# A token number written in a later router step, and expert rows loaded two neighbours to a partition

### Which function is being tuned?

```python
x = L0_attn_hidden_states                      # (8, 256, 256)
x = x + attention(layernorm(x))                # softmax(q k^T, causal) v, projection, bias
x = x + moe(layernorm(x))

def moe(h):                                    # h: 2048 tokens x 256
    probs = softmax(h @ router_weight.T)       # 64 experts
    top_v, top_i = lax.top_k(probs, 8)
    comb = zeros((2048, 64)).at[arange(2048)[:, None], top_i].add(top_v)
    for each expert e:
        gate, up = split(h @ w_gu[e].T, 2)     # 128 + 128
        out += comb[:, e][:, None] * ((silu(gate) * up) @ w_d[e].T)
```

### Which lines change?

On VectorE, the wait for `sent`, the write of the token number into `row_sb`, and the step of `token` to the next sequence move from the end of `add_up(b)` (turn b+1) to the end of `top(b)` (turn b+2); `add_up` gets one drain in their place. Apart from that, phase 2 loads `xt` with another pattern: partition p, tile a held row a*128+p, and now holds row 2p+a. A partition's two rows, 1284 bytes each, are then neighbours in DRAM. For an overflow unit (one tile) the pattern is the same as before. Each row carries its own token number, so the adds follow it.

```diff
+        def in_pairs(dram, r0, n):
+            return dram[bass.ds(r0, n * P), :].rearrange("(p a) n -> p a n", p=P)
...
-                sp.dma_start(xt[:, j, 0:nsub, :], rows_of(rows, r0, nsub)).then_inc(x_loaded[j], 16)
+                sp.dma_start(xt[:, j, 0:nsub, :], in_pairs(rows, r0, nsub)).then_inc(x_loaded[j], 16)
...
             def add_up(b):
...
                 v.tensor_tensor(x2[:, b % 2, :, :], psM[0][:].rearrange("p (t n) -> p t n", t=NT), xb[:, b % 2, :, :],
                                 ALU.add).then_inc(x2_ready, 1)
-                for t in range(NT):
-                    wait(dve, sent[b % 2][t], b // 2 * TOPK * 16)
-                v.tensor_copy(row_sb[:, b % 2, :, ID].bitcast(I32), token[:])
-                dve.drain()
-                v.tensor_scalar(token[:], token[:], float(S), None, ALU.add)
+                dve.drain()
...
             def top(b):
                 dve.wait_ge(logits_ready, b + 1)
                 wait(dve, exp_ready, b)
                 v.reduce_max(neg_top[:], psM[0][:, 0:NT * E].rearrange("p (t e) -> p t e", t=NT), AX.X,
                              negate=True).then_inc(top_ready, 1)
+                for t in range(NT):
+                    wait(dve, sent[b % 2][t], b // 2 * TOPK * 16)
+                v.tensor_copy(row_sb[:, b % 2, :, ID].bitcast(I32), token[:])
+                dve.drain()
+                v.tensor_scalar(token[:], token[:], float(S), None, ALU.add)
```

### Where does the old version spend its time?

One profiled execution on the slowest core, in us unless ns is written; L12 is line 12 of the kernel. 1 busy time (PEld: TensorE's weight loads), 2 busy tenths in 40 slices (PEclk: granted clock), 3 DMA queues, 4 the chain that ended last, 5 costly groups with the idle time before them and its releaser, 6 DMA issues.

```text
span 681.5 us, 12711 instructions
## 1 busy us (share of the span) xinstructions
PE 505.0 (74%) x3181; PEld 359.9 (53%) x3181; DVE 289.1 (42%) x910; ACT 278.2 (41%) x695; POOL 394.9 (58%) x336
## 2 busy tenths in 40 slices
PE   6899997795949488625798879797979878577700
PEld 3455654362616255312686767676757656456500
DVE  3577886684847477540132223222223222223300
ACT  2687885573737365210243334333334332122200
POOL 1201238264553764777187888878788878654630
PEclk9999999796969799956899989999999998797855
DMA  8914294729181755873599999999999999998767
GB/s 285 332 31 146 57 252 150 217 73 269 59 257 65 221 179 177 251 273 134 159 191 244 269 242 269 249 263 247 268 259 252 275 220 246 234 237 220 168 108 162
DMA packets 93373, 139.84 MB, mean 205 GB/s; under 512 B 9488, under 2 KB 77328, under 8 KB 92816
## 3 DMA queue, kind: packets, MB, share of 16 engines
q1 hardware_dynamic: 62416, 88.11, 41.8%
q0 software_dynamic: 28752, 45.30, 33.1%
q10 hardware_dynamic: 2160, 5.90, 2.6%
HBM read 70.07 MB, written 73.40 MB: 211 GB/s over the span
## 4 chain that ended last, share of the span: by engine, by line
DMA 29%; PE 21%; issue 18%; POOL 17%; DVE 7%; DVEq 2%; ACT 2%; SPq 1%; POOLq 1%; ACTq 0%
DMA acc<-y,xt 14%; POOL rows L504 7%; POOL acc L523 6%; DMA xt<-rows 6%; PE psS L919 5%; PE psS L1105 4%; DMA rows<-row_sb,slot_ix 4%; DMA out_dram<-y,xt 3%; PE psS L923 2%; DMA out_dram<-acc 2%; PE psS L937 2%; POOL out_dram L523 2%; PE psO L963 1%; PE psM L996 1%; PE psM L1096 1%
## 5 line engine op out<-in xcount | busy, mean ns | idle before, releaser
L523 POOL DMA_INDIRECT acc<-y,xt x114 | 176.9, 1552 | 62.1 <-issue 28.8
L1105 PE MATMUL psS<-xtT,w_sb 128*128 128x256 f32 (+1 forms) x712 | 156.1, 365 | 0.9 <-issue 0.4
L504 POOL DMA_INDIRECT rows<-row_sb,slot_ix x128 | 123.5, 965 | 54.6 <-issue 43.3
L1105 PEld LDWEIGHTS psS<-xtT,w_sb 128*128 128x128 f32 x712 | 123.0, 201 | 15.1 <-issue 3.8
L875 DVE TENSOR_TENSOR hid<-gate,psS 128x256 f32<-128x256 f32 (+1 forms) x89 | 34.1, 384 | 184.0 <-ACT gate L663 178.7
L558 ACT ACTIVATE probs<-psS,neg_max 128x128 f32<-128x128 f32 (+1 forms) x256 | 85.2, 441 | 54.5 <-DVE neg_max L692 54.2
L1096 PE MATMUL psM<-consts_sb,xt 128*128 128x128 f32 x306 | 53.5, 293 | 59.3 <-DMA xt<-rows 58.9
L919 PE MATMUL psS<-kbd,qT 64*128 64x512 f32 x192 | 58.0, 681 | 46.7 <-DVE pT L700 44.0
L648 ACT COPY xtT<-psM 128x512 f32<-128x512 f32 (+1 forms) x89 | 46.7, 526 | 107.6 <-PE psM L1096 106.5
L1096 PEld LDWEIGHTS psM<-consts_sb,xt 128*128 128x128 f32 x306 | 35.3, 146 | 86.9 <-DMA xt<-rows 60.3
L487 POOL TENSOR_TENSOR qk<-rot_a,rot_b 128x272 f32<-128x272 f32 x16 | 12.5, 778 | 113.7 <-DVE rot_b L724 113.6
(11 more groups left out here) (130 smaller groups left out, 603.4 us busy)
## 6 DMA issues: line engine op xcount, KB each, us to landing
w_sb<-wexpert SPq DMA_DIRECT2D x74, 384.0 KB, 5.3
rows<-zeros SPq DMA_DIRECT2D x64, 321.0 KB, 6.6
xt<-rows SPq DMA_DIRECT2D x64, 321.0 KB, 4.5
w_sb<-wexpert ACTq DMA_DIRECT2D x15, 384.0 KB, 5.6
acc<-zeros SPq DMA_DIRECT2D x18, 256.0 KB, 5.7
out_dram<-acc POOLq DMA_DIRECT2D x4, 1024.0 KB, 9.8
xt<-rows SPq DMA_DIRECT2D x25, 160.5 KB, 4.0
x_sb<-x SPq DMA_DIRECT2D x8, 256.0 KB, 3.9
```

Source lines behind the costliest of these rows:

```text
L504: nc.gpsimd.indirect_dma_start(rows, bass.IndirectOffsetOnAxis(ap=slot_ix[:, par, t, k:k + 1], axis=0), row_sb[:, par, t, :], None).then_i ...
L523: nc.gpsimd.indirect_dma_start(acc[ACC_OF[j]], bass.IndirectOffsetOnAxis(ap=xt[:, j, a, ID:ID + 1].bitcast(U32), axis=0), y[:, j, a, :], N ...
L1105: last = mm(psG[j % 2][:, gu * SLOTS:gu * SLOTS + nsub * P], w_sb[:, j, c * 2 * F + gu * F:c * 2 * F + (gu + 1) * F], xtT[:, j % 2, c, 0:n ...
```

### How fast was the old version?

| what | value |
|---|---|
| time, median of 3 runs | 684.71 us (679.4 to 686.52) |
| time of the profiled execution | 683.73 us |
| its span | 681.5 us |
| busy: PE, DVE, ACT, POOL | 74%, 42%, 41%, 58% |
| L504 POOL, rows<-row_sb (the sends) | x128, 965 ns each, 123.5 us busy |
| L523 POOL, acc<-y,xt (the adds, accumulators 1 and 2) | x114, 1552 ns each |
| L523 POOL, out_dram<-y,xt (the adds, accumulator 0) | x39, 1554 ns each |
| L1105 PE, psS<-xtT,w_sb (expert matmuls) | x712, 156.1 us busy |
| DMA issue xt<-rows, 321.0 KB | x64, 4.5 us from issue to landing |
| DMA issue w_sb<-wexpert, 384.0 KB | x74 (SyncE), 5.3 us |
| DMA packets, all | 93373 |

### What happened to the run time?

Change in run time: -5.1%.

The kernel went from 684.79 to 649.14 us (medians of four runs each; 646.66 to 650.88 after). The ratio is 0.9485, with a 95% interval of 0.943 to 0.954, so the change saves 5.1%.

The account below looks back on a forecast made before the run. VectorE's wait for landed sends was taken to bound phase 1, GpSimd's indirect adds phase 2. 684.7 - 31 (phase 1) - 2 (phase 2) = 651.7, say 652 us, with a range of 640 to 663.

Parts of the forecast that it names:

- The wait was on the path: Phase 1, VectorE in add_up: 33.6 us in five waits for landed sends hold up the copy of pT and PE's scores.
- The same wait, asked for a turn later: Router step of the next turn: the moved wait finds the sends landed, since ScalarE has waited for them there already.
- The new turn length: Phase 1: four turns should shrink from about 37.5 us to about 30.
- 31 us for phase 1: Phase 1: saving taken from the moved wait, 31 us of the 33.6 us that VectorE waits.
- The discount for the fifth wait: Tail of phase 1: the fifth wait may return in part as ScalarE's own, so 31 of 33.6 us taken.
- The 2 us for phase 2: Phase 2: paired loads, 8192 packets fewer, shorten the 18.7 us of waits for earlier adds a little; 2 us saved.
- GpSimd's pace: Phase 2: 42 indirect adds, 1.55 us each with about 0.34 us of issue, fill 79 of 80 us, unchanged.
- The way to the other side: Phase 2: split rows make 128 adds 0.3 us longer, costing 38 us, about 692 us; slower by over 1%: 0.02.

### Why was the prediction right?

**The wait was on the path, and it was the cause.** The prediction said that VectorE stood in add_up for the last sends of the sequence two before, and that the copy of pT for the next scores on PE stood behind it. This was so. The trace before shows 33.6 us in five waits, four of them (32.2 us) on the path, and the kernel fell from 684.79 to 649.14 us when they left. The token move alone took 649.9 us, 0.950 times the kernel before, and the full change with nothing but that wait put back took 685.46 us, with a turn of 37.4 instead of 28.4 us. The main cause of the gain is this wait on an engine that executes in order: the token write needed it, but the work behind it did not.

**The same wait, asked for a turn later, finds the sends landed.** Also right. The token write in the router step has no idle time before it in any of its eight places. The reason given, that ScalarE waits for these sends first, shows only once, with 2.5 us; the other times ScalarE had no wait for them either.

**The new turn length was forecast too long.** The prediction took 31 us for phase 1, mostly from four turns that go from 37.5 to about 30 us, 7.5 us each. They shrank by 9.05, 8.94, 9.37 and 9.76 us, 37.1 together. The term was mis-sized for two reasons. The four waits were 8.04, 7.74, 8.36 and 8.07 us, more than 7.5 each, as their sum already said. And each wait had a price behind it: the four turns lost 4.9 us more than the waits themselves. In the first of the turns PE ran 6 matmuls, 0.91 us of work, in the wait of 8.04 us; the granted clock was 0.69 over the wait, 0.50, the lower level of 1.2 GHz, for the next 4.2 us, and 0.98 in the rest. Over the whole turn PE took 27.40 us at 0.86 where it now takes 25.44 at 1.00. VectorE's own work is the same in both turns, to 0.11 us, so the roughly 1 us beyond the wait is put down to PE's slower matmuls. That the wait brings the slow clock was shown, since both came back when the wait alone was put back (0.50 for 4 us behind it). That turn was 9.0 us longer than without the wait, which was 8.3 us there, so 0.7 us were beyond it. That this is wholly the clock's was read from the rows and is not shown; a kernel with the wait but a busy PE was not tried. The Trainium skill, page "TensorE: Matmul & The Clock Gate", section "What's actually happening", has the array fall to 1.2 GHz when it has been idle and go back to 2.4 GHz once busy; the trace agrees, with 0.50 behind the wait and 0.98 in the rest of the turn.

**The discount for the fifth wait had the wrong reason.** The prediction kept 31 of 33.6 us partly because the fifth wait might return as ScalarE's own wait for these sends. The fifth wait, 1.39 us in the last sequence, was off the path: the slots it could hold up were ready some 4 us before GpSimd needed them. ScalarE did wait once after the change, for 2.5 us, two sequences earlier than that. This wait is on the chain that ended last in the kernel after, but the turn that holds it shrank most, by 9.76 us, and what it cost was not measured apart. The last interval between adds grew from 20.6 to 23.4 us, but it is 23.75 us in the kernel with the paired load alone, where the wait is still in place, so it is not put down to the move; its cause stays open. From 281.6 us (246.0 after) GpSimd has only its 32 last sends to make, with 0.30 us between them, before and after. So what reaches phase 2 is how much earlier the slots of the last sequence but one are ready, 35.6 us: the 37.1 us of the four turns, less 0.4 us by which they began later and 1.1 us lost behind them. The stretch in which the 1.1 us lie, from the residual add of that sequence to its slots, lasts between 20.1 and 21.8 us over the kernels with and without the wait. The first expert rows were read 35.8 us earlier, where 31 were forecast.

**The 2 us for phase 2 were not there.** The prediction expected fewer packets to shorten the waits for earlier adds a little. Alone, the paired load gave 1.0026 (0.9996 to 1.0057), no gain. It removes 8192 packets, but the time of all packets on SyncE's queue stayed between 280.7 and 284.9 us for each of 16 engines, with pairs (280.7 to 284.2) or without (282.1 and 284.9). So two rows in one packet took about as long as the same two rows in two. The Trainium skill, page "DMA: Bandwidth & Descriptors", section "Specifications", puts the least transfer for the full rate at 512 bytes. Rows of 1284 bytes are above that already, and the runs agree that joining two of them gains nothing.

**GpSimd's pace held the phase, as forecast.** The median of its 153 adds is 1552 ns in every kernel, mostly with 0.30 us behind. With SyncE's loads of expert weights cut from 384 to 16 KB from the ninth unit on, the rate of bytes fell from 250 to 163 GB/s, and the kernel took 640.39 us (a single run), only 8.8 us less. GpSimd issued 43 instructions in 80 us instead of 42. The busy share of the DMA engines, above 1.0 in such a stretch, was thus not a sign that bytes set the pace. The packets were as many as before in this run, so it does not speak of their number; only the paired load does, and for the 13% that it takes from one queue. The Trainium skill, page "DMA: Bandwidth & Descriptors", section "SWDGE vs HWDGE vs iDMA", says that the descriptors of GpSimd's DMAs are computed by software on that engine. A time for each add that does not move with the load on the DMA engines agrees with this.

**The way to the other side did not come.** Adds that take 0.3 us longer because even and odd rows are split, a size that no row before the change gave, would have cost 38 us; with the paired load alone the kernel took 1.0026 times as long (at most 1.0057), and the median add stayed at 1552 ns.

The two errors, about 5 us too little in phase 1 and 2 us too much in phase 2, partly cancelled: 652 forecast, 649.14 measured. That the number is within 3 us is to this extent luck.

### What carries over to other kernels?

Put a wait for a buffer in front of the one instruction that needs it, and look at what stands behind it in the engine's order: here a write of 0.17 us to a small column held up the whole attention of another sequence for 8 us. When such a wait goes, expect more than its own length back if PE had fallen to its lower clock behind it (here 37.1 us for waits of 32.2). Price each wait by what is late behind it: one of 1.39 us was off the path and cost nothing. And look at the other engine that waits for the same buffer, here ScalarE, whose one wait of 2.5 us then stood on the chain. Before making the packets on busy DMA engines fewer, ask whether another engine's issue is not the pace, and whether the packets' time goes by their number at all: 13% fewer of them, each joined one twice as long, left it where it was.

### What did the runs show of the hardware that I had not expected?

A pause of 8.04 us in which PE ran six matmuls was followed by 4.2 us at half clock, where four matmuls took 2.08 us instead of 1.13, and the turn lost about 1 us beyond the wait. The slow clock showed itself in the same way in the kernel with the wait put back.

With a third of the bytes gone from phase 2, the DMA engines' busy share fell only from 1.04 to 0.91, and the indirect DMAs' queue took more of their time, not less, by its share: 35.3% of the span with all weights and 38.4% without.

```profile
q0 software_dynamic: 28752, 45.30, 38.4%
```

In time of each engine that is 227.5 us with all weights and 245.1 us with the lighter loads (share times span), for the same packets and bytes. Why they took longer there was not pursued.
